# Attention start-up: first rows in halves, its maxima on ScalarE's queue, fills in another order, experts' weights loaded in the second sequence

## What was changed

The first sequence's 12 row transfers become 24: for the first 256 tokens all 12, then 12 for the other 256, with a semaphore of their own for the first half. The first sequence's maxima are sent from ScalarE's queue. The loads of the first experts' weights leave SyncE's queue in sequence 0 and go ahead of the other weights on ScalarE's. On GpSimd the first power of the normalization comes before `fill_q(0)`, and the third buffer's fills before the third parts of sequence 1; on VectorE the first moments come before `fill_k(0)`. TensorE transposes the first half's maxima two units later.

```diff
+        def spread_halves():
+            sp.wait_ge(rows_filled[0], FILLS)
+            for half in range(2):
+                for i, done in enumerate((part1_done, part2_done, part3_done)):
+                    for n, (parts, rows, terms) in enumerate(((q_parts[i], q_rows[0], TERMS_Q[i]),
+                                                              (k_parts[i], k_rows[0], TERMS_K[i]))):
+                        sp.wait_ge(done, n + 1)
+                        for r_ in terms:
+                            sp.dma_start(rows[r_:SPREAD * D:SPREAD, :, half_of(half)], parts[:, half_of(half)])\
+                              .then_inc((first_rows_loaded, rows_loaded)[half], 16)
...
         load_first(sp)
-        spread(0)
+        spread_halves()
         spread(1)
-        send_max(0, 0)
         for b in range(SEQS):
-            send_max(b, 1)
+            if b >= 1:
+                send_max(b, 1)
             if b + 2 < SEQS:
                 spread(b + 2)
-            if b == 0:
-                sp.wait_ge(constants, constants_count)
-                load_next(sp)
             if b + 1 < SEQS:
                 send_max(b + 1, 0)
...
         fill_constants(pool)
+        norm_in.take_power(pool, 0)
         fill_q(pool, 0)
...
-        norm_in.take_power(pool, 0)
         fill_k(pool, 1)
         third_part(0, 0)
         third_part(0, 1)
         norm_in.take_power(pool, 1)
         fill_q(pool, 1)
-        third_part(1, 0)
-        third_part(1, 1)
         norm_in.take_power(pool, 2)
         fill_k(pool, 2)
         fill_q(pool, 2)
+        third_part(1, 0)
+        third_part(1, 1)
...
+        def send_first_max(half):
+            act.wait_ge(maxT_done, half + 1)
+            for i in range(3):
+                act.dma_start(q_rows[0][MAX_ROW + i:MAX_ROW + i + 1, :, half_of(half)],
+                              max_partsT[i * HEADS:(i + 1) * HEADS, half_of(half)]).then_inc(max_loaded, 16)
...
+                if b == 0 and u == 2:
+                    send_first_max(1)
...
         move_max(0, 0)
+        send_first_max(0)
         apply_in(2)
...
-            if u == 0:
+            if b == 0 and u == 0:
+                pe.wait_ge(first_rows_loaded, ROWS)
+            if u == (HALF if b == 0 else 0):
                 pe.wait_ge(rows_loaded, ROWS * (b + 1))
...
-        move_max(0, 0)
         for u in range(HALF, UNITS):
             scores(0, u)
+            if u == HALF + 1:
+                move_max(0, 0)
...
-        fill_k(dve, 0)
         dve.wait_ge(x_first, X_LOAD)
         norm_in.take_moments(dve, 0, x_tile(0))
+        fill_k(dve, 0)
...
-        later = [(item, weights_1a) for item in items_1a] + [(item, weights_1f) for item in items_1f]
+        later = [(item, weights_0f) for item in items_0f] + [(item, weights_1a) for item in items_1a]
+        later += [(item, weights_1f) for item in items_1f]
```

More of the change, by code:

```diff
@@ L123, in attention_layer @@
                     weights_loaded, weights_count, constants, constants_count,
-                    fill_constants, load_first, load_next, later_loads, sw):
+                    fill_constants, load_first, later_loads, sw):
     HEADS, D = 16, 8
@@ L189, in attention_layer @@
     rows_loaded = sem("rows_loaded")
+    first_rows_loaded = sem("first_rows_loaded")
     v_done = sem("v_done")
@@ L2251, in load_first @@
             queue.dma_start(x[:, TILES:, :], x_view[:, TILES:, :]).then_inc(x_loaded, 16)
-        def load_next(queue):
-            load(queue, items_0f, weights_0f)
-        later = [(item, weights_1a) for item in items_1a] + [(item, weights_1f) for item in items_1f]
+        later = [(item, weights_0f) for item in items_0f] + [(item, weights_1a) for item in items_1a]
+        later += [(item, weights_1f) for item in items_1f]
         def later_loads(queue, n):
@@ L2312, in sandwich_kernel @@
                              w_qkv, w_proj, b_proj, weights_0a, 16 * len(items_0a), constants, 6, fill_constants,
-                             load_first, load_next, later_loads, sw)
+                             load_first, later_loads, sw)
         experts = swiglu_experts_layer(nc, sw_area, ctx, banks, x, added[1], minus_half, w0, sw, at, prepare_rwkv,
```

## The program it belongs to

```python
x = x + _layernorm(_L0_attn_ref(_layernorm(x), W_qkv, W_proj, b_proj))
# _L0_attn_ref, B, T, C = 8, 512, 128; H, D, BS = 16, 8, 128; nb = T // BS
q, k, v = jnp.split(x @ W_qkv, 3, axis=-1)          # each to (B, nb, BS, H, D)
scores = jnp.einsum('bnqhd,bnkhd->bnhqk', q, k) / jnp.sqrt(jnp.float32(D))
scores = jnp.where(tril, scores, -jnp.inf)
scores = scores - jnp.max(scores, axis=-1, keepdims=True)
e = jnp.exp(scores)
p = e / (jnp.sum(e, axis=-1, keepdims=True) + 1e-06)
out = jnp.einsum('bnhqk,bnkhd->bnqhd', p, v).reshape(B, T, C)
return out @ W_proj + b_proj
```

## Baseline

| what | value |
|---|---|
| median of 3 runs | 858.96 us (857.57 to 859.21) |
| the profiled execution's own time | 857.16 us |
| its span | 855.4 us |
| TensorE matmul busy | 696.1 us (81%) |
| VectorE busy | 676.6 us (79%) |
| ScalarE busy | 471.4 us (55%) |
| GpSimd busy | 462.7 us (54%) |
| mean granted TensorE clock | 0.932 |

### Profiler output for the unedited kernel

The page is one execution under the profiler, slowest core; times in us unless marked ns, Lnnn a source line. Parts: engine busy times, 40 slices in busy tenths (PEclk is TensorE's granted clock), DMA queues, the critical chain, the costliest instruction groups (busy, mean ns, idle before and its releaser), DMA issues.

```text
span 855.4 us, 16093 instructions
## 1 busy us (share of the span) xinstructions
PE 696.1 (81%) x5728; PEld 518.6 (61%) x5728; DVE 676.6 (79%) x1802; ACT 471.4 (55%) x939; POOL 462.7 (54%) x487
## 2 busy tenths in 40 slices
PE   3676998898786778888857888887569999999994
PEld 1345776676565667776535555555357777877773
DVE  4466778786875697888788989988768998898974
ACT  4324455555455235434626666765356667877664
POOL 7334455555566356565654454553445566565554
PEclk9579899999999889999979999988789999999998
DMA  5416224742200112211100000000035335534450
GB/s 146 91 27 123 51 49 100 144 90 48 54 4 3 50 51 67 85 51 54 48 1 0 1 1 0 2 0 1 0 126 189 122 137 198 173 122 166 149 186 25
DMA packets 40640, 62.73 MB, mean 73 GB/s; under 512 B 7976, under 2 KB 32184, under 8 KB 37488
## 3 DMA queue, kind: packets, MB, share of 16 engines
q1 hardware_dynamic: 32816, 58.72, 23.9%
q10 hardware_dynamic: 7744, 2.99, 1.8%
HBM read 46.24 MB, written 2.47 MB: 57 GB/s over the span
## 4 chain that ended last, share of the span: by engine, by line
PE 29%; DVE 29%; POOL 14%; issue 12%; ACT 6%; DMA 5%; SPq 4%; POOLq 0%; ACTq 0%; DVEq 0%
PE bank L1465 5%; POOL re_weighed_low L1335 5%; DMA at_q_rows<-at_max_partsT 4%; PE bank L878 2%; DVE sw_gated L1176 2%; PE bank L879 2%; PE bank L880 2%; PE bank L480 2%; PE bank L511 2%; PE bank L485 2%; SPq L236 2%; PE bank L462 2%; DVE sw_hidden L1186 2%; PE bank L527 1%; DVE re_weighed_low L1331 1%
## 5 line engine op out<-in xcount | busy, mean ns | idle before, releaser
L279 POOL TENSOR_SCALAR_AFFINE_SELECT at_probs<-at_probs 128x512 f32<-128x512 f32 x128 | 81.0, 635 | 105.6 <-ACT at_probs L381 104.7
L619 DVE TENSOR_REDUCE at_neg_max<-bank 128x4 f32<-128x512 f32 x128 | 86.2, 686 | 60.8 <-PE bank L485 59.8
L1335 POOL TENSOR_TENSOR re_weighed_low<-re_weighed,re_weighed_high 128x512 fp32r<-128x512 f32 x64 | 86.2, 1347 | 84.0 <-ACT re_weighed_high L1398 73.9
L381 ACT ACTIVATE at_probs<-bank 128x512 f32<-128x512 f32 x128 | 75.8, 594 | 90.2 <-PE bank L511 90.0
L1524 DVE SCALAR_TENSOR_TENSOR re_weighed<-bank,b,re_coefs 128x512 f32<-128x512 f32 x120 | 87.7, 743 | 16.1 <-PE bank L880 13.7
L1398 ACT ACTIVATE re_weighed_high<-re_weighed 128x512 fp32r<-128x512 f32 x128 | 77.7, 627 | 19.2 <-DVE re_weighed L1524 9.9
L1393 ACT ACTIVATE re_weighed<-re_weighed 128x512 f32<-128x512 f32 x64 | 40.3, 629 | 46.4 <-DVE re_weighed L1524 46.4
L1027 POOL TENSOR_TENSOR sw_weighed<-sw_hidden,sw_coefs 128x512 f32<-128x512 f32 x32 | 41.1, 1284 | 45.0 <-DVE sw_hidden L1186 44.9
L480 PE MATMUL bank<-at_mask,ident_bf 128*128 128x512 bf16 x128 | 52.2, 407 | 11.5 <-DVE at_neg_max L619 7.8
L1331 DVE SCALAR_TENSOR_TENSOR re_weighed_low<-re_weighed,re_weighed_high 128x512 fp32r<-128x512 f32 x64 | 61.0, 953 | 0.0
L511 PE MATMUL bank<-at_q_rows,at_k_rows 128*128 128x128 bf16 x512 | 50.2, 223 | 11.6 <-DMA at_q_rows<-at_max_partsT 9.5
(11 more groups left out here) (302 smaller groups left out, 1970.3 us busy)
## 6 DMA issues: line engine op xcount, KB each, us to landing
re_coefs<-rer_coefs_kept SPq DMA_DIRECT2D x24, 1280.0 KB, 7.1
sw_coefs<-swr_coefs_kept SPq DMA_DIRECT2D x64, 128.0 KB, 2.9
at_q_rows<-at_q SPq DMA_DIRECT2D x48, 128.0 KB
at_k_rows<-at_k SPq DMA_DIRECT2D x48, 128.0 KB
out<-x_tokens SPq DMA_DIRECT2D x8, 256.0 KB, 2.5
w<-in_L_ffn_eW ACTq DMA_DIRECT2D x2, 960.0 KB
at_q_rows<-at_max_partsT SPq DMA_DIRECT2D x48, 8.0 KB, 2.4
x_tokens<-in_L_attn_x SPq DMA_DIRECT2D x1, 256.0 KB, 2.9
```

The costliest lines, as they stand in the source:

```text
L279: pool.affine_select(out=slot, in_=slot, compare_op=ALU.is_ge, fill=0.0, base=0, pattern=[[0, GROUP], [1, P]], channel_multiplier=-1)\
L381: act.activation(probs[:, n % PROBS, :], key_bank[u % 2][:, :], ACT.Exp, scale=SCALE)\
L619: dve.tensor_reduce(neg_max[:, t, g * GROUP:(g + 1) * GROUP], score_bank[u % 2][:, :].rearrange("p (j k) -> p j k", k=P), AX.X, ALU.max, n ...
L1335: low = engine.tensor_tensor(weighed_low[:, s, :], weighed[:, i % HIDDEN, :], weighed_high[:, s, :].bitcast(FP32), ALU.subtract)
```

## Forecast, written ahead of the run

The prediction took the first 115 us or so to be bound by transfers and waits, not TensorE's work. It summed 7 (start) + 6 (wait and clock) - 2 (weights on ScalarE's queue) = 11, from 858.96 to 848 us, range 842 to 855.

## Measured

New time over old: 0.9956, so close to no change.

The changed kernel took 854.99 us (median of 7 runs, 851.59 to 855.73), the kernel before, run beside it, 857.61 (7 runs, 857.25 to 859.21): a ratio of 0.9956, 95% interval 0.9939 to 0.9973. It is faster by 0.4%, where 11 us (1.3%) were forecast and the range began at 842 and ended at 855. The profiled execution took 855.16 us with a span of 853.4; before it was 857.16 with 855.4.

The account below looks back on a forecast made before the run.

Parts of the forecast that it names:

- The path and the sum for the first two sequences: First 115 us or so: bound by transfers and waits, not TensorE's work; gains 7 + 6 less 2 make 11 us.
- The start: Sequence 0 up to the joint loop: scores 5 us sooner less 1 to 2, the cast 5 more; counted as 7.
- The rows in halves: Start of sequence 0: half rows arrive sooner, the projection becomes the limit; scores start 5 us sooner, 1 to 2 lost.
- The wait of 5.80 us at sequence 1 and the clock: Start of sequence 1: without the weight loads perhaps 1 us of wait stays; 5 us gained, 1 more by the clock.
- The weights on ScalarE's queue: Sequence 1: large loads hold ScalarE once, partly hidden, with more traffic beside the third sequence's rows; 2 us lost.
- Time won early reaches the end nearly whole: After the first 115 us or so: a chain of sequences and layers, so early gains should last nearly whole.
- The strongest way to a slower end: Doubled row transfers each cost as much as whole ones; second sequence's rows some 10 us later, ScalarE's holds exposed: 862 us.

## Looking back

### Why the prediction was wrong

**The main cause: the list of weights was shifted, and that cost at sequence 5 nearly what the moved loads won at sequence 1.** ScalarE issues one entry of a list in every second unit. Putting the experts' seven loads at its head pushed the two loads of 960 KB of the last layer from sequence 3 into units 7 and 11 of sequence 4, the second just ahead of the maxima of sequence 5 (issued at 178.52 us; the maxima at 178.83 to 180.07). Those landed after 11.13 us instead of 7.42, and TensorE waited 4.61 us for them instead of 0.89; with 1.2 us more at a lower clock behind the wait, the lead over the kernel before (how much earlier the same instruction starts) fell from 11.7 to 6.9 us. With these loads at their old places and nothing else undone the kernel took 850.45 us instead of 854.59. The move of the loads alone, put into the kernel before, took 858.50 beside 857.43: its lead rose to 6.5 us and fell to 0.8 at sequence 5. With an empty gap in the list behind the second large load, so that ScalarE was not held, the wait was still 4.49 us and the time 854.11: it is the late landing of the maxima, not the held engine. The packets show the way: with the large loads among them, the row transfers of sequence 6 ahead of these maxima took 20.0 us instead of 16.1, and the maxima's last data moved only as those rows ended.

This is 4.1 us of the 8.4 by which the forecast missed (11 us forecast, 2.6 measured). With the large loads at their old places the kernel was 7.0 us faster than the one before. Of the 4 us that are missing even then, the start, with 4.8 us where 7 were counted, accounts for 2.2; in that kernel 1.8 us of the lead also went at the start of sequence 4, where the large loads then stood.

Point by point:

- *The path and the sum for the first two sequences* (bound by transfers and waits; 11 us in all): right in their total, in part by luck, as the start brought 2.2 us less than counted and the weights in sequence 1 cost 2 us less. The lead was 10.7 us near the end of sequence 1 and 11.7 at 182 us of the span.
- *The start, 7 us expected:* the mechanisms were right, the size was not. The scores started 5.1 us earlier, at 26.05, and the cast of the maxima took 0.18 instead of 5.59 us, so that the joint loop began 11.9 us earlier. But TensorE then waited 4.68 us for the first maxima, which landed at 47.8 as the second sequence's rows finished, and its clock was 0.65 over the next 10 us. 4.8 us were left. The forecast had seen that the second sequence's rows start hardly sooner, and counted 2 us for it; 7.1 went, about 4.8 by the wait and 2.3 by the clock behind it, for which it had counted nothing.
- *The rows in halves,* which were to give 3 to 4 us net of the start: with the rows whole and all else changed the kernel took 852.57 us, no slower. The scores then start at 29.85 instead of 26.05, and the key scores at 48.00 all the same. The halves won time ahead of a wait that took it back.
- *The wait of 5.80 us at sequence 1 and the clock, 6 us expected (5 and 1):* 1.73 us of the wait stayed, and the lead rose by 5.9 us, from 4.8 to 10.7: 4.1 by the wait and 1.8 by the clock, which was 0.69 in the kernel before. Right in the mechanism; its two sizes were each off by about 1 us, in opposite directions, and that they cancelled in the sum is luck.
- *The weights on ScalarE's queue, 2 us lost in sequence 1:* this is the step that failed. It charged the move for sequence 1, where it cost nothing (each issue took 0.39 us at most, and the lead did not fall), and did not follow the list behind the moved entries. The two rows it read for the price of large loads, holds of 2.88 and 4.01 us, stood behind the very loads that the change would shift. The cost it named, a held engine, was not the one that counted either: the price was the late maxima at sequence 5, 4.9 us of lead.
- *Time won early reaches the end nearly whole:* wrong for the same reason; the list is bound to the loop's units, so a shift of it acts 100 us behind the edit. Of what was left at sequence 5, the profiled execution lost 2.7 us more at 606 to 616 us, where its clock was 0.50 against 0.78 for the same work in the kernel before. In a second profile of the changed kernel the clock was 0.81 there, and 5.3 us of lead reached the last layer. Single executions spread accordingly (851.59 to 855.73 us in the first runs, 851.85 to 858.13 in the later ones); the median gain of 2.6 to 2.8 us lies near the lower of the two profiled leads, and how often such a loss comes was not measured.
- *The strongest way to a slower end* (half rows as dear as whole ones) did not come about: 24 half transfers took from 12.50 to 29.84 us, 12 whole ones before from 13.74 to 31.03, 17.3 us each way.

What each part is worth alone: the changes of the start with the loads left as before took 854.21 us, as little as the whole change. The moved loads brought something only once the large loads were kept away from sequence 5's maxima.

What stays open: why the large loads cost less in sequence 3 than in sequence 4. In the changed kernel with these loads put back in sequence 3, ScalarE's queue was held for up to 5.56 us and TensorE waited 1.85 us; a place where they cost nothing was not looked for. The record narrows it. The maxima of the next sequence are moved at unit 10. In sequence 3 the loads go at units 9 and 13, one on each side of it; in sequence 4 they went at units 7 and 11, the second right ahead of the sending. In the kernel before (two loads on ScalarE's queue, then the landing of the maxima of sequence 4 from the chain of waits):

```profile
157.99 0.39 ACTq L2261 DMA_DIRECT2D w<-in_L_ffn_eW  x1
...
165.07 0.39 ACTq L2261 DMA_DIRECT2D w<-in_L_ffn_eW  x1
```

```profile
163.39 7.82 DMA at_q_rows<-at_max_partsT
```

There the row transfers beside the loads took 16.4 us, and 17.2 in the changed kernel with the loads put back, against 20.0 in sequence 4. No run moved the loads by single units to show that this is the reason. Nor was it tried which of GpSimd's and VectorE's reordered fills shortens the cast.

### What to carry to other kernels

When a list is issued at a fixed pace, an entry put at its head moves every entry behind it: find the large ones, and see which small urgent transfer each will now stand beside. Price such a move for the whole list, not only at its head. And before counting time won ahead of a wait, look what else ends that wait: here the first maxima came with the second sequence's rows, whether the scores had started at 26 or at 30 us.

### What the runs showed of the hardware

- Issuing a small transfer on another queue did not bring it past the bulk traffic as a whole. The first maxima went on ScalarE's queue, with the second sequence's rows on SyncE's, and landed 7.63 us after their issue, when those rows were done: the DMA share was 0.50 up to 47.80 us and 0.00 behind it. In sequence 5 it was the other way round, maxima on SyncE's queue and the 960 KB load on ScalarE's, and they took 11.13 us. By the packets in the trace, only part of such a transfer is late: of the 48 pieces of 512 B of the first maxima, 24 moved at 40.24 to 41.62 us, straight past the rows, and 24 only at 45.20 to 46.95, while the rows kept the DMA share at 0.50. TensorE waits for the last of them. The Trainium skill, "DMA: Bandwidth & Descriptors", section "Queues, rings and completion order", says that the semaphore increment of a transfer lands only after every earlier write of that DMA engine, across its queues. The traces do not show that rule as the cause of either delay, as the data packets of the maxima themselves moved late. Its section "Issuing engines are not separate DMA queues" says that transfers of all issuing engines run interleaved on the same 16 DMA engines, and the traces agree: from 173.4 to 189.7 us the packets of the 960 KB loads and of the rows moved side by side, and the rows took 20.0 us instead of 16.1.
- Row transfers of half the size were no dearer by the byte: 17.3 us for the same 1.5 MB as 24 transfers or as 12. The issue took the same 0.6 us for either size.
- VectorE's cast from f32 to bf16 of 128x32 took 5.59 us while GpSimd filled 128x4096 f32 twice (3.51 us each), and 0.18 us with no fill beside it. In the kernel before with only the loads moved, the first such cast came just ahead of the fills and took 0.18 us, and the second, beside them, took 6.80.
- TensorE's granted clock was lower behind its long waits for the maxima: after 4.61 us of waiting it was 0.83 over the next 10 us, after 4.20 us in another execution 0.68, and after 4.68 us at the start 0.65. With a wait of 0.89 us at the same place it stayed at 1.00.
- The same work at 606 to 623 us ran at a clock of 0.50 in one execution and of 0.78 and 0.81 in two others, with no difference between the kernels there; that moved one execution by 2.7 us. A granted clock of 1.00 is 2.4 GHz and one of 0.50 is 1.2 GHz; the values between are means over a stretch.
